# Cross-attention tail: value products moved, six score banks at the end, a reciprocal shared by two engines

### What does this kernel compute?

```python
q = (h @ q_w + q_b).reshape(B, T, H, HD).transpose(0, 2, 1, 3)      # B=8, T=100, H=16, HD=8
k = (enc @ k_w + k_b).reshape(B, S, H, HD).transpose(0, 2, 1, 3)    # S=1444
v = (enc @ v_w + v_b).reshape(B, S, H, HD).transpose(0, 2, 1, 3)
attn = jnp.einsum('bhtd,bhsd->bhts', q, k) * scale
attn = jax.nn.softmax(attn, axis=-1)
ca = jnp.einsum('bhts,bhsd->bhtd', attn, v).transpose(0, 2, 1, 3).reshape(B, T, C)
x = x + ca @ out_w + out_b
```

### Which lines change?

Three things change. The batches of six value products, which stood after scores 11, 17, 23, 29, 35, 41 and 47 and at the end, now stand after scores 6, 18, 26, 31, 35 and 41, with twelve at the end. Scores 36 to 47 rotate over banks 4, 5, 6, 0, 1, 2 instead of 4, 5, 6. The last of the three pieces of sums is split: 44 of its 100 columns are summed into bank 2, and ScalarE makes their reciprocal as exp(-ln(x)), while VectorE does the other 56. The last transposes of the maxima stand one score later, ScalarE's copy of them two exponentials later, and the second piece of the sums three scores later.

```diff
--- before.py
+++ after.py
@@ -202,7 +202,7 @@
         RATE = dict(
             kproj=4, kh_done=4, kl_done=4, vproj=3, v_copied=4, ones_k=2, ones_v=1,
             qr_full=2, qr_high=2, qr_split=2, qbd_first=2, qbd_last=3, smax=UNITS8, max_read=UNITS8, left_max=1, left_moved=1, nm_max=5, nm_high=5, nm_low=5, nm_left=1, nmT=4,
-            nm_split=4, st=4 * NT, exp8=4 * NT, pv8=4 * NT, pv_copied=4, sums8=3, rec8=3, on8=3,
+            nm_split=4, st=4 * NT, exp8=4 * NT, pv8=4 * NT, pv_copied=4, sums8=3, rec8=3, sums_b=1, ln_b=1, rec_b=1, on8=3,
             self_q=1, self_k=1, self_v=1, s_q=2, s_k=2, s_v=1, s_ones=1, self_scores=4, self_max=4, self_sub=4, self_exp=4,
             self_turned=4, self_pt=4, self_pv=1, self_rec=1, self_norm=1, self_oT=1, self_oTc=2,
             s8_q=1, s8_k=1, s8_v=1, s8_qc=1, s8_kc=1, s8_vc=1, s8_ones=1, s8_seen=1, s8_max=2, s8_turned=2, s8_shifted=2,
@@ -584,7 +584,15 @@
         END = [UNIT_ORDER.index(9 * g + 8) + 1 for g in range(4)]
         POS = {u: i for i, u in enumerate(UNIT_ORDER)}
         AHEAD = 3
-        BATCH = 6
+        VALUES_AFTER = {6: 6, 18: 12, 26: 18, 31: 24, 35: 30, 41: 36}
+        VALUES_BEFORE = {k: done - 6 for k, done in VALUES_AFTER.items()}
+
+        def score_bank(k):
+            return 4 + k % 3 if k < 3 * NT else (4, 5, 6, 0, 1, 2)[k % 6]
+
+        def last_in_score_bank(k):
+            return max([before for before in range(k) if score_bank(before) == score_bank(k)], default=-1)
+
 
         def chunks_after(i):
 
@@ -662,10 +670,12 @@
 
         def st_pe(pe, n, g, c):
             k = NT * g + c
-            pe.wait_ge(*at("exp8", n, k - 2))
+            pe.wait_ge(*at("exp8", n, last_in_score_bank(k) + 1))
+            if score_bank(k) < 4:
+                pe.wait_ge(*at("max_read", n, UNITS8))
             if c == 0:
                 pe.wait_ge(*at("nm_split", n, g + 1))
-            pe.matmul(PS[0:TC[c], 4 + k % 3, 0:GQ], Kcat[:, g, TO[c]:TO[c] + TC[c]], Qbd[:, g, :],
+            pe.matmul(PS[0:TC[c], score_bank(k), 0:GQ], Kcat[:, g, TO[c]:TO[c] + TC[c]], Qbd[:, g, :],
                       start=True, stop=True).then_inc(sem("st"), 1)
 
         def pv_pe(pe, n, g, c):
@@ -682,10 +692,12 @@
 
 
 
-        COPY_AT = {NT * (g + 1) + BATCH: g for g in range(3)}
+        COPY_AT = {after + 1: done // NT - 1 for after, done in VALUES_AFTER.items() if done % NT == 0}
         PIECES = [(0, 2), (2, 3), (3, 4)]
-        SUMS_AT = {4 * NT - 10: 0, 4 * NT - 4: 1}
-        NM_LAST = 3 * NT - 3
+        SUMS_AT = {4 * NT - 10: 0, 4 * NT - 1: 1}
+        NM_LAST = 3 * NT - 2
+
+        SHARED = slice(356, 400)
 
         def piece_cols(p):
             return slice(S * PIECES[p][0], S * PIECES[p][1])
@@ -695,7 +707,10 @@
             pe.wait_ge(*at("pv_copied", n, PIECES[p][1]))
             pe.wait_ge(*at("nm_split", n, 4))
             pe.wait_ge(*at("rec8", n, p))
-            pe.matmul(PS[:, 3, piece_cols(p)], sel, osb[:, piece_cols(p)], start=True, stop=True).then_inc(sem("sums8"), 1)
+            if p == 2:
+                pe.matmul(PS[:, 2, SHARED], sel, osb[:, SHARED], start=True, stop=True).then_inc(sem("sums_b"), 1)
+            cols = slice(piece_cols(p).start, SHARED.start if p == 2 else piece_cols(p).stop)
+            pe.matmul(PS[:, 3, cols], sel, osb[:, cols], start=True, stop=True).then_inc(sem("sums8"), 1)
 
         def cross8_pe(pe, n, src):
             cross_q_pe(pe, n, src)
@@ -720,15 +735,15 @@
                     st_pe(pe, n, issued // NT, issued % NT)
                     if issued == NM_LAST:
                         nm_pe(pe, n, 3)
-                    if issued % BATCH == BATCH - 1 and issued > BATCH:
-                        if issued < 2 * BATCH:
+                    if issued in VALUES_AFTER:
+                        if VALUES_BEFORE[issued] == 0:
                             pe.wait_ge(*at("v_copied", n, 4))
-                        for k in range(issued + 1 - 2 * BATCH, issued + 1 - BATCH):
+                        for k in range(VALUES_BEFORE[issued], VALUES_AFTER[issued]):
                             pv_pe(pe, n, k // NT, k % NT)
                     if issued in SUMS_AT:
                         sums_pe(pe, n, SUMS_AT[issued])
                     issued += 1
-            for k in range(4 * NT - BATCH, 4 * NT):
+            for k in range(max(VALUES_AFTER.values()), 4 * NT):
                 pv_pe(pe, n, k // NT, k % NT)
             sums_pe(pe, n, 2)
             ln_open(pe, 4 * n)
@@ -737,7 +752,7 @@
                 ln_terms(pe, 4 * n, O8, lo, hi)
 
 
-        NM_AT = [0] + [chunks_after(END[g] + AHEAD - 1) for g in range(1, 3)] + [NM_LAST]
+        NM_AT = [0] + [chunks_after(END[g] + AHEAD - 1) for g in range(1, 3)] + [NM_LAST + 1]
 
         def cross8_act(act, n):
             for i, (bank, part) in enumerate(QUERIES):
@@ -769,9 +784,13 @@
                 c = k % NT
                 act.wait_ge(*at("st", n, k + 1))
                 act.wait_ge(*at("pv8", n, k - RING + 1))
-                act.activation(PT8[0:TC[c], k % RING, :], PS[0:TC[c], 4 + k % 3, 0:GQ], ACT.Exp, scale=S8)\
+                act.activation(PT8[0:TC[c], k % RING, :], PS[0:TC[c], score_bank(k), 0:GQ], ACT.Exp, scale=S8)\
                    .then_inc(sem("exp8"), 1)
             pv_copy(act, n, 3)
+            act.wait_ge(*at("sums_b", n, 1))
+            act.activation(lnv[:, 0:44], PS[:, 2, SHARED], ACT.Ln).then_inc(sem("ln_b"), 1)
+            act.wait_ge(*at("ln_b", n, 1))
+            act.activation(rec[:, SHARED], lnv[:, 0:44], ACT.Exp, scale=-1.0).then_inc(sem("rec_b"), 1)
 
         def pv_copy(act, n, g):
             act.wait_ge(*at("pv8", n, NT * (g + 1)))
@@ -817,8 +836,11 @@
                     centre_sub(dve, k)
                 part = piece_cols(p)
                 dve.wait_ge(*at("sums8", n, p + 1))
-                dve.reciprocal(rec[:, part], PS[:, 3, part]).then_inc(sem("rec8"), 1)
+                cols = slice(part.start, SHARED.start if p == 2 else part.stop)
+                dve.reciprocal(rec[:, cols], PS[:, 3, cols]).then_inc(sem("rec8"), 1)
                 dve.wait_ge(*at("rec8", n, p + 1))
+                if p == 2:
+                    dve.wait_ge(*at("rec_b", n, 1))
                 dve.tensor_tensor(O8[:, lo:hi, :], osb[:, part].rearrange("p (g q) -> p g q", q=S),
                                   rec[:, part].rearrange("p (g q) -> p g q", q=S), ALU.mult).then_inc(sem("on8"), 1)
```

### What did one profiled run look like?

One profiled execution on the slowest core, in us unless ns is written; L12 is line 12 of the kernel. 1 busy time (PEld: TensorE's weight loads), 2 busy tenths in 40 slices (PEclk: granted clock), 3 DMA queues, 4 the chain that ended last, 5 costly groups with the idle time before them and its releaser, 6 DMA issues.

```text
span 319.3 us, 7499 instructions; the slowest of 8 cores (315.3 to 319.3 us)
## 1 busy us (share of the span) xinstructions
PE 301.3 (94%) x3014; PEld 244.6 (77%) x3014; DVE 195.3 (61%) x429; ACT 169.3 (53%) x429; POOL 63.2 (20%) x64
## 2 busy tenths in 40 slices
PE   8999979899997999999999999899999999899997
PEld 7576758779985788877788879677678879777676
DVE  3798763646397787877733528977452445887441
ACT  1757757335368676677426133477841322377753
POOL 9457914000300000000005933000010522000000
PEclk9999986999999999999999999999999999999999
DMA  7179920000090000000006673000000476000000
GB/s 173 63 171 340 300 86 4 2 0 2 0 366 15 0 2 1 0 2 1 2 0 245 128 126 102 1 2 3 2 6 0 56 151 145 2 3 3 2 2 6
DMA packets 4566, 20.08 MB, mean 63 GB/s; under 512 B 1877, under 2 KB 2153, under 8 KB 4020
## 3 DMA queue, kind: packets, MB, share of 16 engines
q1 hardware_dynamic: 3392, 18.32, 20.3%
q0 software_dynamic: 832, 1.14, 2.6%
q10 hardware_dynamic: 308, 0.14, 0.2%
HBM read 12.32 MB, written 0.05 MB: 39 GB/s over the span
## 4 chain that ended last, share of the span: by engine, by line
PE 81%; DVE 13%; ACT 3%; issue 2%; DVEq 0%; ACTq 0%
PE PS L678 9%; PE PS L668 9%; PE PS L1296 8%; DVE mx L805 6%; PE PS L643 6%; PE PS L263 6%; PE PS L1278 5%; PE PS L1263 5%; PE PS L441 2%; PE PS L1462 2%; DVE mx L1372 2%; PE PS L272 2%; PE PS L284 2%; PE PS L353 2%; PE PS L430 2%
## 5 line engine op out<-in xcount | busy, mean ns | idle before, releaser
L805 DVE TENSOR_REDUCE mx<-PS 128x1 f32<-128x482 f32 (+2 forms) x114 | 67.5, 645 | 15.3 <-PE PS L643 14.8
L772 ACT ACTIVATE PT<-PS 128x400 f32<-128x400 f32 x144 | 60.3, 513 | 12.0 <-PE PS L668 11.4
L668 PE MATMUL PS<-Qbd,Kcat 128*128 128x400 f32 x144 | 48.2, 386 | 1.6 <-ACT Qbd L762 0.8
L643 PE MATMUL PS<-Kcat,Qbd 128*128 128x482 f32 (+1 forms) x108 | 46.2, 435 | 0.3 <-issue 0.3
L668 PEld LDWEIGHTS PS<-Qbd,Kcat 128*128 128x128 f32 x144 | 25.7, 188 | 13.0 <-ACT PT L772 8.0
L678 PE MATMUL PS<-PT,Vaug 128*32 128x100 f32 (+1 forms) x1152 | 30.4, 256 | 1.6 <-issue 1.6
L1372 DVE TENSOR_REDUCE mx<-PS 128x1 f32<-128x482 f32 (+3 forms) x39 | 24.9, 655 | 10.6 <-PE PS L1278 10.6
L678 PEld LDWEIGHTS PS<-PT,Vaug 128*32 128x32 f32 (+1 forms) x1152 | 25.4, 112 | 7.1 <-issue 5.0
L1333 ACT ACTIVATE P<-PS,shift 128x482 f32<-128x482 f32 (+1 forms) x36 | 23.7, 660 | 10.8 <-DVE shift L1379 10.7
L1339 ACT ACTIVATE Ph<-PS 128x512 fp32r<-128x512 f32 (+4 forms) x39 | 22.5, 579 | 11.6 <-PE PS L1263 11.4
L1387 DVE TENSOR_TENSOR Pl<-PS,Ph 128x512 fp32r<-128x512 f32 (+4 forms) x39 | 25.7, 662 | 3.9 <-ACT Ph L1339 3.8
(11 more groups left out here) (280 smaller groups left out, 537.5 us busy)
## 6 DMA issues: line engine op xcount, KB each, us to landing
Kcat<-kh SPq DMA_DIRECT2D x22, 180.5 KB, 3.9
W<-in_w SPq DMA_DIRECT2D x1, 2944.0 KB, 12.2
wc<-in_w1c SPq DMA_DIRECT2D x1, 2688.0 KB, 18.2
ws<-in_w1s SPq DMA_DIRECT2D x1, 2048.0 KB, 10.6
Kcat<-kl SPq DMA_DIRECT2D x11, 180.5 KB, 3.7
W<-in_w SPq DMA_DIRECT2D x1, 1920.0 KB, 9.4
Kleft<-kh POOLq DMA_DIRECT2D x16, 45.1 KB, 4.7
W<-in_w SPq DMA_DIRECT2D x2, 320.0 KB, 7.4
```

Source lines behind the costliest of these rows:

```text
L643: last = pe.matmul(out, Qbd[:, t // 3, q0:q0 + 128], Kcat[:, t // 3, part], start=True, stop=True)
L668: pe.matmul(PS[0:TC[c], 4 + k % 3, 0:GQ], Kcat[:, g, TO[c]:TO[c] + TC[c]], Qbd[:, g, :], start=True, stop=True).then_inc(sem("st"), 1)
L772: act.activation(PT8[0:TC[c], k % RING, :], PS[0:TC[c], 4 + k % 3, 0:GQ], ACT.Exp, scale=S8)\
L805: dve.tensor_reduce(mx8[:, t, k:k + 1], PS[:, i % 3, 0:cols], AX.X, ALU.max)\
```

### How long did it take before?

| | us |
|---|---|
| time, median of 3 runs (322.56 to 351.54) | 323.13 |
| the profiled execution's own time | 321.12 |
| its span on the slowest core | 319.3 |
| TensorE matmul busy | 301.3 (94%) |
| VectorE busy | 195.3 (61%) |
| ScalarE busy | 169.3 (53%) |
| maxima of the first pass, L805, 114 reductions | 67.5 |
| exponentials, L772, 144 | 60.3 |
| turned scores, L668, 144 matmuls | 48.2 |

### Did it help?

New time over old: 0.970, so faster.

The kernel after took 312.82 us (median of 4 executions, 311.66 to 315.76) where the kernel before took 323.11 us in the same comparison: a ratio of 0.970 with an interval of 0.962 to 0.979. Timed again in another session, the same change took 312.45 us beside 319.47: a ratio of 0.978, 0.974 to 0.982. What differs between the two is the kernel before, whose median was 323.1, 320.3 and 319.5 us in three sessions, while the kernel after took 312.8 and 312.5. Ratios and intervals are of executions in the faster of the chip's two states; the kernel before also had one of 351.54 us in the slower.

The account below looks back on a forecast made before the run. VectorE's maxima bound the attentions while units last, then TensorE, held in places by ScalarE. Per attention 0.96 - 0.2 + 0.83 + 0.1 = 1.7 us, 5.1 for three, lowered to 4.1 for the first: 319.0 us, range 316.8 to 321.9.

Parts of the forecast that it names:

- three batches away from them will cost 0.69 us each: Between maxima in each 8-wide cross-attention: VectorE gaps of 1.18, 0.69 and 1.16 us become three of 0.69, 0.96 us less.
- my 2.07: Predicted VectorE idle time in each attention after the move, three gaps of 0.69 us, against 3.03 us before.
- The batch moved behind the last unit of the first pass only trades places: End of the units: moving this value batch gains nothing; 0.2 us taken off each attention's gain for TensorE's wait on that unit.
- 0.76 for each attention, 2.3 in all: Predicted gain from moving the value batches: 0.96 us from VectorE's gaps, less 0.2 us for TensorE's wait on the last unit.
- six banks bring the two triples of scores that waited for ScalarE: After the units: triples of 1.13 and 1.20 us both fall to 0.75 us, 0.83 us less in each attention.
- The shared reciprocal is worth 0.1 us for each attention: End of each attention: reciprocal falls from 0.78 to 0.51 us, the second sums matmul costs perhaps 0.2, leaving about 0.1.
- The first attention gains less: First 8-wide cross-attention: lower clock and place between loads reduce the total expected gain from 5.1 to 4.1 us.
- The slower side: Exponentials 24 and 30 wait for value products: 2.4 us lost per attention less gains of 1.7, 325.2 us; slower by over 2%: 0.04.

### Why the kernel got faster, and where the prediction was wrong

**Main cause.** TensorE, which issues in program order, waited less. (A unit is one of the 38 score tiles of the first pass, whose row maxima VectorE takes; a value batch is six chunks of value products, 48 matmuls that take 1.17 us; a triple is three turned scores of the second pass in a row.) That came in two nearly equal halves. With scores 36 to 47 alone in six banks instead of three, the kernel took 316.67 us beside 320.34, because two triples of scores in each attention no longer waited for ScalarE's exponentials (1.13 and 1.20 us became 0.54 and 0.57). With the value batches alone moved it took 316.66 us beside 320.34, because two of them now stand where TensorE had time to spare: put back one at a time in the whole change, they cost 1.04 and 2.07 us. On undisturbed cores (granted clock 1.00, no stall) the three attentions together lost 3.64, 3.46 and (shared reciprocal) 0.43 us, of 7.49 for the whole change; of the 0.43, 0.3 are the reciprocal's own, and the rest are two changed idle times of VectorE that are not explained. The Trainium skill, "PSUM — Partial Sum Buffer", section "Engine vs sequencer instructions", says that matmuls "start and complete in program order". The traces agree: of the 96 value matmuls at the end none ran before the last score had its bank.

**The prediction gave 319.0 us (316.8 to 321.9), and 312.8 was measured: the direction was right, but 4.1 us were forecast where 10.3 were measured, and 7.0 in a second comparison.** By its steps:

- *A value batch leaves VectorE idle for 1.16 to 1.18 us where it follows the transposes of the maxima and for 0.69 elsewhere, so three batches away from them will cost 0.69 us each.* The gaps of the new places were 0 after score 6, 0.29 + 0.18 after 18 and 1.18 after 26. Their sum of 1.65 is not far from my 2.07, but that is luck, as no single gap was 0.69. The rule was misread: the gap depends on how far TensorE had got ahead of VectorE. Right behind the transposes it has no lead, and the gap is 1.1 to 1.3 us; but the batch after 26 stands three units behind them and left 1.18 as well, as VectorE had already been waiting just before it. With the second batch put after score 12, right behind the transposes, a gap of 1.29 came back and the second and the third attention took 0.5 us more each.
- *The batch moved behind the last unit of the first pass only trades places, and 0.2 us comes off.* This failed, and it is the main error. Behind the last unit TensorE waits for others: in the chain of before for VectorE's last maxima and the steps behind them (1.4 us), and with only this batch put back ahead of the last unit for ScalarE (0.51 us). The batch fills that wait: put back, it cost 0.7 us in each attention, 2.07 us in all. The first batch alone, put back from score 6 to score 11, cost 1.04 us in all, as TensorE has slack while VectorE takes the nine maxima between the first and the second set of negated maxima (5.12 us of VectorE alone in the chain of before); the forecast had no term for that slack. These two are 3.1 of the 3.46 us that the places gave, where I had 0.76 for each attention, 2.3 in all; 0.35 us stay unassigned. (The 3.1 are measured in the whole change and the 3.46 in the kernel before, so this is a comparison and not a sum.)
- *Behind the units, six banks bring the two triples of scores that waited for ScalarE (1.13 and 1.20 us) to 0.75 us each, 0.83 less.* The mechanism was right and its size off: I took for TensorE's own pace a triple behind a value batch, in which the first score takes 0.38 us. The waiting triples stand behind the sums and went to 0.54 and 0.57: 1.24 us less. With the banks alone that was 3.64 us in the kernel against 2.5.
- *The shared reciprocal is worth 0.1 us for each attention.* Right: the reciprocal fell from 0.78 to 0.51 us, the time from its start to the end of the multiplication by 0.28, and the second sums matmul cost 0.18. With only this edit the kernel took 319.38 us beside 320.34, a ratio of 0.997 (0.993 to 1.001), so no change clear of noise. For the two functions that ScalarE runs, "ScalarE: Activation LUTs" of the Trainium skill, section "Table sets: the hidden batching unit", states one table load for a logarithm and an exponential of one set; the trace agrees, as the exponential starts 0.03 us after the logarithm ends.
- *The first attention gains less, as it runs at a lower clock and between loads.* It did gain less, 1.83 us against 3.01 and 2.65, and 1.0 us less is what I had taken off. But that is luck, as the reason was another: on undisturbed cores the granted clock was 1.00 there in both kernels. The chain of waits after shows VectorE with other work ahead of the last reciprocal there, the centring of output weights, which the shorter tail no longer hides:

```profile
52.49 1.23 DVE wmean L323
...
53.74 0.18 DVE wmean L325
...
53.94 1.08 DVE W L334
...
55.09 0.51 DVE rec L840
```

From the last negated maxima to the last reciprocal the first attention took 11.15 us, the other two 10.77, so 0.38 us was given back to this new wait. With the banks alone, where the second piece of the sums stands three scores earlier, the difference was 0.06 (10.51 beside 10.45), so the later place of those sums, which puts the second reciprocal and the centring behind it later, is the likely cause; it was not tried alone. Another part lies between the third and the fourth set of negated maxima (8.11 us beside 7.72 in the other two attentions). There the three-column copy of the maxima, which takes 0.17 us elsewhere, took 1.33, and it ended within 0.03 us of a copy of 1408 columns on GpSimd (bias rows of a later block, 36.04 to 37.40 us). The transposes behind it started 0.17 us later after the set and took 0.45 us in the chain instead of 0.23, 0.39 in all:

```profile
36.09 1.33 DVE L860 CAST nmrow<-nm 128x3 fp32r<-128x3 f32 x1
...
37.72 0.45 PE PS L668 x3
...
281.52 0.17 DVE L860 CAST nmrow<-nm 128x3 fp32r<-128x3 f32 x1
...
282.97 0.23 PE PS L668 x3
```

In the kernel before, the same GpSimd copy ended at 36.73 us and VectorE's small copy began at 36.71, so the two hardly met: the earlier maxima brought them together. Wherever the third set began before the GpSimd copy was over (five of the nine profiles), one of VectorE's small steps took 0.81 to 1.37 us and ended 0.02 to 0.03 us after it, on all 40 cores profiled; in the four profiles where the set came later none did (32 cores), and with the second batch after score 12, one of these four, the first attention took 6.97 us for this stretch where the others took 6.95. With the first batch back at score 11 the step took 0.83 us and the stretch 7.61 beside 7.57, which gives back most of what that place cost the first attention. How the one engine held up the other is not shown. The 0.38 and the 0.39 us are 0.77 of the 0.82 us by which the first attention gained less than the third; the second gained another 0.35 by its changed idle time.

- *The slower side: the ring holds 12 tiles, so exponentials 24 and 30 must wait for value products 12 and 18, and TensorE for them.* This did not come. ScalarE did wait for value matmuls, 5.0 us in nine waits in the whole kernel where it had none before, but TensorE's waits for exponentials ahead of value matmuls were 2.6 us in all, 2.1 before, and the time from one set of negated maxima to the next fell.

**Why the measured difference was larger still than the 7.5 us.** The first comparison gave 10.3 us. Undisturbed cores give 7.5, and the second session 7.0. The slowest core counts, and in both profiles that was one whose TensorE stalled and whose clock then fell: in the profile of before core 1 had a granted clock of 0.50 from 48 to 52 us and its first attention took 50.16 us instead of 46.14; in that of after core 0 had 0.68 there and took 47.28 instead of 44.3. Both kernels have this. The kernel before was at 323.1 us in one session and at 319.5 and 320.3 in two others, which ran on two different chips, while its undisturbed cores took 316.0 and 316.1 us in those two and 315.3 to 316.2 in the profile of the first. So I put the 2.8 us by which 10.3 is more than 7.5 down to disturbed cores and not to the change. That is argued and not shown: what disturbs a core, and why more in one session, was not tried.

### What carries over to other kernels?

Before moving a block of independent work on an engine that issues in order, find in the chain of waits where another engine stands alone (here VectorE's maxima between the first and the second set of negated maxima, and the steps behind the last unit): the block is cheapest there, and anywhere else it costs up to its length, less the lead that the engine has. It is not free there either: of 1.17 us for a batch, these two places won 0.4 to 0.6 and 0.7 us. When banks are added to take a wait away, read the engine's own pace from a piece in the same surroundings, not from the shortest row nearby with another predecessor. And when a tail gets shorter, look what other work was parked in it on the other engines, and what the earlier steps now run beside.

### What did the runs show of the hardware?

The first score matmul behind a batch of value matmuls took 0.38 us in the chain of waits, the ones behind it 0.18, though all have 400 columns. That is 0.2 us for each batch; these runs don't show whether the change of tile shape or the weight load is what costs.

In five of the nine profiles, one core's TensorE stood still for 1.14 to 1.56 us within a value batch of the first attention (at 42.7 us on core 1 in that of before, 1.56 us), with nothing that it waited for in the trace. That core's first attention was 1.9 to 4.0 us longer than on the others. In three of the five its granted clock fell after the stall, to 0.50, 0.57 and 0.68 in a stretch of 4 us, and the attention was 3.0 to 4.0 us longer; in two it stayed at 1.00, and the attention was 1.9 to 2.7 us longer (the 2.7 with a second stall of 0.99 us in it). So the stall costs time without the fall, and a granted clock of 1.000 alone does not show that a core ran undisturbed. What makes TensorE stand still, or the clock fall, was not tried.

VectorE's copy of three columns took 0.17 us alone and up to 1.37 beside a GpSimd copy of 1408 columns, and it then ended 0.02 to 0.03 us after that copy.
